# Side sums ahead of the tap products, the product under them, another tail order and another operation order on VectorE

## The chip, the cores and the metric

The kernel runs on the 8 cores of one Trainium2 chip, each core with 4 of the 32 images and no exchange between cores. The metric is the device time of the slowest core in microseconds (us). A core has TensorE (PE, matrix products into PSUM), VectorE (DVE), ScalarE (ACT), GpSimd (POOL) and SyncE (SP, which issues the DMAs here). They run their own queues in order and meet at semaphores.

## What is computed

The input is 32 x 64 x 128 x 128 in f32. Cut to what matters:

```
x = x + conv3x3(sign(gn(x)), sign(w0))          # layer 0; gn: group norm, 32 groups
v = gn(x)
h = w_in @ v                                    # 64 -> 256 channels
h = irfft2(rfft2(8x8 patches of h) * fft)       # a gain per channel and frequency
h = depthwise conv3x3(h, w_dw)
x1, x2 = split(h)                               # 128 + 128 channels
x = x + w_out @ (gelu(x1) * x2)                 # layer 1
```

## The kernel before

An image is cut into 16 strips of 8 rows; a core has N = 64 strips. The main loop runs over steps t = 0 to 67, a pipeline over the strips. In step t, TensorE mixes the channels of strip t in the frequency domain (`mix`, two halves q, into `mixed_h`), goes back to pixels for strip t - 1 (`pixels`, four groups of products into the single bank `fresh`, copied out by ScalarE's `keep_pixels`), starts the taps of strip t - 3 (`start_taps`: two columns of the three of the first channel half, from rows that SyncE copied into `band`), turns and transforms strip t + 1 (`turn`, `spectrum`), projects strip t - 4 (`project`) and runs layer 0's convolution for strip t + 19 (`conv`). `turn`, `spectrum`, `project`, `conv` and the side sums share one PSUM bank, `side`, in a fixed order of uses (`bank_uses`): each waits until the one before has been emptied, mostly by ScalarE.

The side sums are the statistics of the two group norms. Once per image `sums_mean` adds channel sums over a group (the mean of layer 0), `own_mean` and `own_var` do the same for the mean and the variance of layer 1. They are products with a 128 x 128 matrix `average` and 1 or 8 columns.

VectorE adds the depthwise taps of strip t - 3 that TensorE leaves (`add_taps`): three operations on the first channel half ("A" in `ORDER`, sums[0], the last of them written to `gate`) and seven on the second ("B", sums[1], the last written to `second`). Each waits for the one before it on the same half. The first B waits for ScalarE's `seed`, which writes the first tap of the second half; `seed` of the next strip waits for the last B of this one. TensorE's `start_taps` of the next strip waits for the last A. ScalarE's `multiply` makes a ninth tap's product, which GpSimd's `join` adds to `second`; GpSimd's `gate_part` multiplies by the GELU and `residual` adds the projection to x. GpSimd's `frame` multiplies by the gains for one half of a strip.

The last strips (from TAIL = N - 4 on) take all three tap columns on TensorE, and have seven B operations and no A. For them, `gelu` reads sums[0] and `start_taps` waits for the GELU of the strip before.

Ahead of the loop the x of two images is loaded, 16 x-tiles and more, the convolution of the first 19 strips is done (`first_conv`), and the first norm's statistics are made.

Of the kernel before, what the change touches and what calls it, by code (L numbers as in the profile page):

```python
# [14 lines left out]
HID = 128  # L15
# [24 lines left out]
FIRST_FRAMES = 3  # L40
WEIGHT_LOADS = 6

# [7 lines left out]
ADDED_TAP = 8  # L50
ORDER = "BBBBBABABA"

# [33 lines left out]
def side_work(t):  # L86

    out = {}
    if real(t + STEP_LEAD):
        out["step"] = t + STEP_LEAD  # L90
    if t == 1:
        out["stats"] = (FIRST_STATS,)
    elif t == 0:
        out["stats"] = (FIRST_STATS - 2, FIRST_STATS - 1)
    elif t % 2 == 0 and t + STAT_LEAD < N:
        out["stats"] = ((t + STAT_LEAD) // 2,)
    if t % 2 == 1 and t + SIGN_LEAD < N:
        out["sign"] = (t + SIGN_LEAD) // 2
    if (t + SIGN_LEAD) % STRIPS == 0 and t + SIGN_LEAD < N:
        out["mean"] = (t + SIGN_LEAD) // STRIPS  # L100
    if t + CONV_LEAD < N:
        out["conv"] = t + CONV_LEAD
    if t + CONV_LEAD - 1 < N:
        out["moments"] = t + CONV_LEAD - 1
    if (t + 2) % STRIPS == 0 and t + 2 < N:
        out["spread"] = (t + 2) // STRIPS
    return out


def bank_uses():  # L110

    order = [(-1, name) for name in ("M0", "G", "M1", "T", "S0", "S1", "D")]
    for t in range(N + 4):
        work = side_work(t)
        for name, there in (("T", "step" in work), ("D", "step" in work), ("M", "mean" in work),
                            ("S0", "spread" in work), ("P", t >= 4), ("C", "conv" in work),
                            ("S1", "spread" in work)):
            if there:
                order.append((t, name))
    return {use: n + 1 for n, use in enumerate(order)}  # L120
# [10 lines left out]
def preact_layers(nc, x, w0, w_in, w_dw, w_band, fft, w_out, square, pick, out):  # L131
    ctx = ExitStack()
    with ctx:
# [3 lines left out]
        def sem(name):  # L137
            return ctx.enter_context(nc.semaphore(name))
# [53 lines left out]

        first_weights = sem("first_weights")
        weights_in = sem("weights_in")
# [79 lines left out]
        def _(sp):  # L274
# [31 lines left out]
            for g in range(STRIPS // 2):  # L306
                load(g)
            sp.dma_start(sq[:, :, :], square).then_inc(first_weights, 16)
            sp.dma_start(w0_sb, w0).then_inc(first_weights, 16)
            for dst, src in ((pick_sb, pick), (fft_sb, fft), (w_out_sb[:, :], w_out), (w_in_sb[:, :], w_in),  # L310
                             (w_dw_sb[:, :, :], w_dw.rearrange("(c p) t -> p c t", p=HID)), (w_band_sb[0:3 * QUAD, :], w_band)):
                sp.dma_start(dst, src).then_inc(weights_in, 16)
# [32 lines left out]
        def _(pool):  # L345
# [47 lines left out]
            for t in range(N + 4):  # L393
                work = side_work(t)
                if real(t - 4) and t - 4 < LAST:
                    join(t - 4)
                    gate_part(t - 4)
                if real(t) and t >= FIRST_FRAMES:
# [5 lines left out]
                if "conv" in work:  # L404
                    conv_part(work["conv"], t)
                if "spread" in work:
                    spread_part(work["spread"], USES[t, "S1"])

        @block.scalar
        def _(act):  # L410
# [129 lines left out]
            for g in range(STRIPS // 2):  # L540
                stat_part(g)
            act.wait_ge(first_weights, 16 * 2)
            nc.scalar.activation(w_conv[:, :], w0_sb, ACT.Sign).then_inc(conv_signs, 1)
            mean_part(0)
            act.wait_ge(pool_cleared, 7)
# [15 lines left out]
            for t in range(N + 4):  # L561
# [7 lines left out]
                if real(t - 1):  # L569
                    keep_pixels(t - 1, 0, 0)  # L570
                if "step" in work:
                    keep_turned(USES[t, "T"])
# [6 lines left out]
                if "step" in work:  # L579
                    keep_spectrum(work["step"], USES[t, "D"])  # L580
                if "mean" in work:
                    mean_part(work["mean"])
                if real(t - 1):
# [3 lines left out]
                if real(t - 1):  # L587
                    keep_pixels(t - 1, 1, 1)
                if real(t - 3):
                    multiply(t - 3)  # L590
                if real(t) and t and t % RING == 0:
# [7 lines left out]
                if "sign" in work:  # L599
                    sign_part(work["sign"])  # L600
                if "spread" in work:
                    variance_part(USES[t, "S1"])

        @block.tensor
        def _(pe):
# [19 lines left out]
            def conv(bank, m):  # L625

                _, s = place(m)
                pe.wait_ge(signed, min(m // 2 + 1 + m % 2, STRIPS // 2 * (m // STRIPS + 1)))
                row = 1 + PAIRS * s
# [11 lines left out]
            def turn(n, use):  # L641
                side_bank(use)
                x1_ready(pe, n)
                for r in range(PAIRS):
                    last = nc.tensor.transpose(side[:, 128 * r:128 * r + 128], strip_x(n)[:, r, :], ident)  # L645
                last.then_inc(side_full, 1)
# [8 lines left out]
            def mix(n, q):  # L655
                u = 2 * n + q
                pe.wait_ge(side_free, USES[n - STEP_LEAD, "D"])
                if u - 1 < 2 * FIRST_FRAMES:
                    pe.wait_ge(framed, u)
                else:  # L660
                    pe.wait_ge(copied, u - 2 * FIRST_FRAMES)
# [6 lines left out]
            def pixels(n, q, c):  # L668
                u = 2 * n + q
                pe.wait_ge(framed, u + 1)  # L670
                pe.wait_ge(kept, 4 * n + 2 * q + c)
# [5 lines left out]
            def pe_taps(n, q, rows, columns):  # L677

                pe.wait_ge(band_in[n % BAND_RING], 192 * (n // BAND_RING + 1))
                for dx in range(columns):  # L680
# [39 lines left out]

            pe.wait_ge(first_weights, 16 * 2)
            sums_mean(0, USES[-1, "M0"])
            pe.wait_ge(weights_in, 16 * WEIGHT_LOADS)
            side_bank(USES[-1, "G"])
            nc.tensor.matmul(side[:, 0:2 * HID], pick_sb, fft_sb, start=True, stop=True).then_inc(side_full, 1)
            pe.wait_ge(conv_signs, 1)
# [5 lines left out]
            for m in range(STRIPS - 1):  # L732
                first_conv(m)
            sums_mean(1, USES[-1, "M1"])
            first_conv(STRIPS - 1)
# [8 lines left out]
            for t in range(N + 4):  # L744
# [3 lines left out]
                if real(t - 1):  # L748
                    pixels(t - 1, 0, 0)
                if real(t - 3) and t - 3 < LAST:  # L750
                    start_taps(t - 3)
# [6 lines left out]
                if "step" in work:  # L758
                    spectrum(USES[t, "D"])
                if "mean" in work:  # L760
                    sums_mean(work["mean"], USES[t, "M"])
                if "spread" in work:
                    own_mean(work["spread"], USES[t, "S0"])
                if real(t - 1):
# [3 lines left out]
                if real(t - 1):  # L768
                    pixels(t - 1, 1, 1)
                if "conv" in work:  # L770
                    side_bank(USES[t, "C"])
                    conv(side[:, :], work["conv"]).then_inc(side_full, 1)
                if "spread" in work:
                    own_var(work["spread"], USES[t, "S1"])
                if t - 2 == LAST:
# [7 lines left out]
        def _(dve):  # L783
            nc.vector.memset(plane[:, :, :, 0:1], 0.0).then_inc(vector_cleared, 1)
            nc.vector.memset(plane[:, :, :, W + 1:W + 2], 0.0).then_inc(vector_cleared, 1)
            dve.wait_ge(first_weights, 16 * 2)
            dve.wait_ge(weights_in, 16 * WEIGHT_LOADS)
            for dy in range(3):
                last = nc.vector.tensor_copy(blocks[QUAD * dy:QUAD * dy + QUAD, :],
                                             ident[QUAD * dy:QUAD * dy + QUAD, QUAD * dy:QUAD * dy + QUAD])  # L790
            last.then_inc(vector_cleared, 1)
            dve.wait_ge(vector_cleared, 3)
            nc.vector.tensor_tensor(diagonals[0:3 * QUAD], blocks[0:3 * QUAD].unsqueeze(1).broadcast_to([3 * QUAD, 12, QUAD]),
                                    w_band_sb[0:3 * QUAD].unsqueeze(2).broadcast_to([3 * QUAD, 12, QUAD]),
                                    ALU.mult).then_inc(diagonals_done, 1)
            dve.wait_ge(side_full, USES[-1, "G"])
            nc.vector.tensor_copy(gains[:, :], side[:, 0:2 * HID]).then_inc(side_free, 1)

            def conv_moments(m):
# [55 lines left out]
            def first_add(m):  # L855
                dve.wait_ge(first_full, m + 1)
                nc.vector.tensor_tensor(flat(strip_x(m)), first_bank[m % 4], flat(strip_x(m)), ALU.add).then_inc(first_x1, 1)

            first_add(0)
            for m in range(1, STRIPS):  # L860
                first_add(m)
                conv_moments(m - 1)
            conv_moments(STRIPS - 1)
            aggregate(0)
# [6 lines left out]
            for t in range(N + 4):  # L871
                work = side_work(t)
                if t < FIRST_FRAMES:
                    frame(t, 0)
                    frame(t, 1)
                if "spread" in work:
                    aggregate(work["spread"])
                add_taps(t - 3, 0, 2)
                if "moments" in work:
                    conv_moments(work["moments"])  # L880
                add_taps(t - 3, 2, 6)
                if "spread" in work:
                    spread_part(work["spread"], USES[t, "S0"])
                add_taps(t - 3, 6, 14)

# [87 lines left out]
```

## Time and profile before

| | before |
|---|---|
| median of 3 runs | 987.66 us |
| profiled execution | 987.73 us |
| its span, slowest of 8 cores | 985.9 us (the fastest core 981.0) |
| TensorE busy | 919.1 us, 93% |
| VectorE busy | 842.7 us, 85% |
| GpSimd busy | 723.3 us, 73% |
| ScalarE busy | 695.4 us, 71% |
| chain that ended last | GpSimd 64%, issue 21%, TensorE 9% |

Busy time is the share in which an engine works; for TensorE the ends of products are modelled. What a wait is worth is read from the timeline of a step.

### The profile page before, as it was taken

How to read it: one execution, taken by the hardware profiler on the slowest of the kernel's cores; microseconds unless marked ns; L12 is line 12 of the kernel's file. 1: busy time of each engine (PE TensorE's matmuls, PEld its weight loads, DVE VectorE, ACT ScalarE, POOL GpSimd, SP SyncE). 2: the span in 40 equal slices, each digit the busy share in tenths (PEclk: the TensorE clock that was granted, in tenths of full speed). 3: DMA queues.
4: the chain of work that ended last, by engine and by line, in shares of the span. 5: the costliest groups of instructions: out<-in, count | busy, mean ns of one | idle time of the engine just before them, and what ended most of it. 6: DMA issues, size and time to landing. Idle time of an engine off the chain costs nothing.

```text
span 985.9 us, 18673 instructions; the slowest of 8 cores (981.0 to 985.9 us)
## 1 busy us (share of the span) xinstructions
PE 919.1 (93%) x6814; PEld 530.0 (54%) x6814; DVE 842.7 (85%) x753; ACT 695.4 (71%) x1018; POOL 723.3 (73%) x379
## 2 busy tenths in 40 slices
PE   0889999999999999999999999999999999999975
PEld 0246555555556555655555565556555555566521
DVE  0563999989889998998889999999999999999866
ACT  3735877877687778777767777777677777777632
POOL 0002688878888898888789888988788888888752
PEclk9999999999999999999999999999999999999977
DMA  9908667877677888576667665575566666665651
GB/s 195 220 3 187 139 154 171 187 163 164 154 165 163 175 188 176 129 166 147 138 140 172 150 148 133 124 159 134 118 144 153 152 141 148 140 151 133 141 136 33
DMA packets 123550, 146.24 MB, mean 148 GB/s; under 512 B 16500, under 2 KB 98628, under 8 KB 123460
## 3 DMA queue, kind: packets, MB, share of 16 engines
q1 hardware_dynamic: 123460, 145.04, 66.2%
q8 instruction: 56, 0.92, 0.4%
q14 instruction: 34, 0.28, 0.1%
HBM read 25.96 MB, written 16.78 MB: 43 GB/s over the span
## 4 chain that ended last, share of the span: by engine, by line
POOL 64%; issue 21%; PE 9%; SPq 2%; DVE 1%; ACT 1%; DMA 1%; POOLq 0%; ACTq 0%; DVEq 0%
POOL filtered L369 22%; POOL second L376 14%; POOL gate L382 14%; POOL X L386 8%; POOL X L390 6%; PE sums L682 2%; PE fresh L673 2%; SPq L304 2%; PE sums L635 1%; PE sums L631 1%; PE mixed_h L664 1%; DVE sums L851 1%; DMA w_band_sb<-in_w_band 1%; PE side L651 0%; PE side L707 0%
## 5 line engine op out<-in xcount | busy, mean ns | idle before, releaser
L851 DVE SCALAR_TENSOR_TENSOR sums<-plane,w_dw_sb,sums 128x1024 f32<-128x1024 f32 (+1 forms) x510 | 632.0, 1273 | 85.1 <-ACT sums L511 76.7
L673 PEld LDWEIGHTS fresh<-sq,filtered 128*128 128x128 f32 x2048 | 247.8, 191 | 99.8 <-issue 93.8
L673 PE MATMUL fresh<-sq,filtered 128*128 128x128 f32 x2048 | 294.6, 287 | 4.6 <-ACT plane L489 3.8
L369 POOL TENSOR_TENSOR filtered<-copied_h,gains 128x1024 f32<-128x1024 f32 x122 | 289.7, 2374 | 4.2 <-PE fresh L673 2.5
L682 PE MATMUL sums<-band,diagonals 96*32 96x512 f32 x2064 | 241.0, 609 | 11.8 <-DVE gate L851 5.6
L489 ACT COPY plane<-fresh 128x512 f32<-128x512 f32 x256 | 151.1, 590 | 61.1 <-PE fresh L673 51.8
L386 POOL TENSOR_TENSOR X<-projected,X 128x512 f32<-128x512 f32 x63 | 81.0, 1286 | 147.2 <-ACT projected L538 147.2
L382 POOL TENSOR_TENSOR gate<-second,gate 128x1024 f32<-128x1024 f32 x63 | 148.8, 2361 | 10.0 <-ACT gate L526 0.8
L376 POOL TENSOR_TENSOR second<-product,second 128x1024 f32<-128x1024 f32 x63 | 150.6, 2391 | 0.9 <-ACT product L516 0.9
L664 PE MATMUL mixed_h<-w_in_sb,spectra 64*128 64x256 f32 x1024 | 145.2, 402 | 1.0 <-DVE filtered L826 1.0
L478 ACT COPY copied_h<-mixed_h 128x1024 f32<-128x1024 f32 x122 | 122.8, 1006 | 32.8 <-PE mixed_h L664 32.8
L682 PEld LDWEIGHTS sums<-band,diagonals 96*32 96x32 f32 x2064 | 61.6, 111 | 143.3 <-issue 122.7
L664 PEld LDWEIGHTS mixed_h<-w_in_sb,spectra 64*128 64x128 f32 x1024 | 88.2, 186 | 38.4 <-issue 29.5
L459 ACT COPY turned<-side 128x512 f32<-128x512 f32 x64 | 37.5, 586 | 88.8 <-PE side L645 88.8
L851 DVE SCALAR_TENSOR_TENSOR second<-plane,w_dw_sb,sums 128x1024 f32<-128x1024 f32 (+1 forms) x65 | 81.7, 1259 | 0.1
L390 POOL TENSOR_TENSOR X<-from_side,X 128x512 f32<-128x512 f32 x45 | 58.3, 1295 | 30.5 <-ACT from_side L455 30.5
L851 DVE SCALAR_TENSOR_TENSOR gate<-plane,w_dw_sb,sums 128x1024 f32<-128x1024 f32 x60 | 76.5, 1275 | 0.0
L516 ACT ACTIVATE product<-plane,w_dw_sb 128x1024 f32<-128x1024 f32 x64 | 73.7, 1152 | 0.0
L707 PE MATMUL side<-gate,w_out_sb 128*64 128x512 f32 x252 | 68.8, 624 | 3.6 <-POOL gate L382 1.7
L511 ACT ACTIVATE sums<-plane,w_dw_sb 128x1024 f32<-128x1024 f32 x64 | 71.5, 1117 | 0.6 <-DVE second L851 0.2
L538 ACT COPY projected<-side 128x512 f32<-128x512 f32 x63 | 36.9, 586 | 46.6 <-PE side L707 46.6
L651 PE MATMUL side<-sq,turned 128*128 128x128 f32 x512 | 67.8, 275 | 0.2 <-ACT stat L435 0.2
(82 smaller groups left out, 709.7 us busy)
## 6 DMA issues: line engine op xcount, KB each, us to landing
band<-plane SPq DMA_DIRECT2D x768, 130.0 KB, 2.5
X<-in_x SPq DMA_DIRECT2D x64, 256.0 KB, 5.8
result<-X SPq DMA_DIRECT2D x126, 128.0 KB, 2.5
stat_x<-in_x SPq DMA_DIRECT2D x32, 256.0 KB, 6.7
filtered<-in_w SPq DMA_DIRECT2D x1, 288.0 KB, 7.2
sq<-in_square SPq DMA_DIRECT2D x1, 256.0 KB, 7.0
result<-X SPq DMA_DIRECT2D x4, 64.0 KB, 2.1
w_in_sb<-in_w_in SPq DMA_DIRECT2D x1, 128.0 KB
```

What stands on the lines that cost most here:

```text
L369: nc.gpsimd.tensor_tensor(filtered[:, u % UNITS, :, :], copied_h[:, u % 2, :, :], gains[:, :].unsqueeze(1).broadcast_to([128, 4, 2 * HID]) ...
L376: nc.gpsimd.tensor_tensor(second[:, :, :], product[:, :, :], second[:, :, :], ALU.add).then_inc(joined, 1)
L382: nc.gpsimd.tensor_tensor(g, flat(second[:, :, :]), g, ALU.mult).then_inc(gated, 1)
L386: nc.gpsimd.tensor_tensor(flat(strip_x(n)), projected[:, :], flat(strip_x(n)), ALU.add).then_inc(result_done, 1)
L390: nc.gpsimd.tensor_tensor(flat(strip_x(m)), from_side[:, :], flat(strip_x(m)), ALU.add).then_inc(x1_done, 1)
L478: nc.scalar.copy(copied_h[:, u % 2].rearrange("p a b -> p (a b)"), mixed_h[:, :, :, :].rearrange("p a b c -> p (a b c)")).then_inc(copied, 1)
L489: nc.scalar.copy(plane[:, c, top:top + 4, 1:W + 1], fresh[:, :, :]).then_inc(kept, 1)
L516: nc.scalar.activation(product[:, :, :], window(n, 1, ADDED_TAP, 0, PS), ACT.Copy, scale=w_dw_sb[:, 1, ADDED_TAP:ADDED_TAP + 1]).then_inc( ...
L664: last = nc.tensor.matmul(mixed_h[:, p, i, :], spectra[64 * p:64 * p + 64, n % 2, 2 * q + i, :], w_in_sb[64 * p:64 * p + 64, :], start=Tru ...
L673: last = nc.tensor.matmul(fresh[:, r, :], filtered[:, u % UNITS, 2 * (r % 2) + r // 2, HID * c:HID * c + HID], to_pixels, start=True, stop ...
L682: last = nc.tensor.matmul(rows[QUAD * g:QUAD * g + QUAD], diagonals[0:3 * QUAD, 4 * dx + g, :], band[0:3 * QUAD, n % BAND_RING, g, 4 * q:4 ...
L851: nc.vector.scalar_tensor_tensor(out=goes, in0=window(n, c, tap, row, rows), scalar=w_dw_sb[:, c, tap:tap + 1], in1=there, op0=ALU.mult, o ...
```

## The change

The side sums move on all engines: TensorE's come in front of `start_taps`, and the spread's work is spread over three steps (VectorE's `aggregate` in the first, `own_mean` in the second, `own_var` in the third) instead of one. ScalarE does `multiply` right after the side sums' reads, ahead of `keep_turned`, and no longer at the end of the step. The order of the taps is "BBBBABBBAA", so that the second half closes with the eighth and not the ninth of the ten operations (the moments come as one more among them). In step 64 `start_taps` goes behind all the pixel groups. Several waits that other waits cover are left out. At the start, `average` is loaded alone and first, `ident` and the two transform matrices last; the product for the gains and VectorE's diagonals go behind the fourth and fifth convolution.

```diff
-ORDER = "BBBBBABABA"
+ORDER = "BBBBABBBAA"
...
-    if (t + 2) % STRIPS == 0 and t + 2 < N:
-        out["spread"] = (t + 2) // STRIPS
+
+    for name, ahead in (("together", 3), ("spread_mean", 2), ("spread", 1)):
+        if (t + ahead) % STRIPS == 0 and t + ahead < N:
+            out[name] = (t + ahead) // STRIPS
...
                 if real(t - 1):
                     keep_pixels(t - 1, 0, 0)
+                if "mean" in work:
+                    mean_part(work["mean"])
+                if "spread" in work:
+                    variance_part(USES[t, "S1"])
+                if real(t - 3):
+                    multiply(t - 3)
                 if "step" in work:
                     keep_turned(USES[t, "T"])
...
             def mix(n, q):
                 u = 2 * n + q
-                pe.wait_ge(side_free, USES[n - STEP_LEAD, "D"])
+                if q == 0:
+
+                    pe.wait_ge(side_free, USES[n - STEP_LEAD, "D"])
                 if u - 1 < 2 * FIRST_FRAMES:
                     pe.wait_ge(framed, u)
-                else:
+                elif q:
                     pe.wait_ge(copied, u - 2 * FIRST_FRAMES)
...
                     pixels(t - 1, 0, 0)
-                if real(t - 3) and t - 3 < LAST:
+                if "mean" in work:
+                    sums_mean(work["mean"], USES[t, "M"])
+                if "spread_mean" in work:
+                    own_mean(work["spread_mean"], USES[t, "S0"])
+                if "spread" in work:
+                    own_var(work["spread"], USES[t, "S1"])
+                if real(t - 3) and t - 3 < LAST and t != N:
                     start_taps(t - 3)
...
                     pixels(t - 1, 1, 1)
+                if t == N:
+                    start_taps(t - 3)
```

On VectorE, in a step of the middle, `sums` is an operation on either half, `second` the last on the second half and `gate` the last on the first. Before:

```order
L851 SCALAR_TENSOR_TENSOR sums<-plane,w_dw_sb,sums 128x1024 x2
L802 BN_STATS moments<-X 128x6
L851 SCALAR_TENSOR_TENSOR sums<-plane,w_dw_sb,sums 128x1024 x6
L851 SCALAR_TENSOR_TENSOR second<-plane,w_dw_sb,sums 128x1024
L851 SCALAR_TENSOR_TENSOR gate<-plane,w_dw_sb,sums 128x1024
```

And on the same engine and step of the change:

```order
L853 SCALAR_TENSOR_TENSOR sums<-plane,w_dw_sb,sums 128x1024 x2
L804 BN_STATS moments<-X 128x6
L853 SCALAR_TENSOR_TENSOR sums<-plane,w_dw_sb,sums 128x1024 x5
L853 SCALAR_TENSOR_TENSOR second<-plane,w_dw_sb,sums 128x1024
L853 SCALAR_TENSOR_TENSOR sums<-plane,w_dw_sb,sums 128x1024
L853 SCALAR_TENSOR_TENSOR gate<-plane,w_dw_sb,sums 128x1024
```

The last operation on the second half has moved one place forward, and one more on the first half stands between it and `gate`.

On TensorE, in the step with the spread's mean before, the product on `mean_var` stands behind the spectrum (`turned`):

```order
L673 MATMUL fresh<-sq,filtered 128x128 x3
L651 MATMUL side<-sq,turned 128x128 [waits side_free]
L651 MATMUL side<-sq,turned 128x128 x3
L611 MATMUL side<-mean_var,sq 128x1 [waits side_free,own_moments]
L673 MATMUL fresh<-sq,filtered 128x128 [waits kept,framed]
```

In the change, on TensorE in the same step, it stands between the first pixel group and the tap products (`band`):

```order
L684 MATMUL fresh<-sq,filtered 128x128 [waits kept,framed]
L684 MATMUL fresh<-sq,filtered 128x128 x3
L615 MATMUL side<-mean_var,sq 128x1 [waits side_free,own_moments]
L694 MATMUL sums<-band,diagonals 32x512 [waits band_in1,tapped]
L694 MATMUL sums<-band,diagonals 32x512 x15
```

The side sum has moved from behind the third user of the bank to ahead of the first in the step, and the second half of the tap products has lost its own wait.

## Rows read from the trace of the kernel before

**Rows 1.** Windows: start:end, length, busy (instructions) by engine, clock, DMA share, GB/s.

```profile
687.06:726.74 39.68, 38.10 (x295) 23.52 (x293) 36.69 (x34) 27.73 (x42) 32.63 (x19) 1.00 0.58 134
505.36:519.33 13.97, 13.95 (x108) 8.15 (x106) 11.36 (x11) 10.82 (x16) 11.93 (x7) 1.00 0.59 136
202.85:218.19 15.34, 14.23 (x110) 8.38 (x108) 14.23 (x13) 11.30 (x20) 11.91 (x7) 1.00 0.84 185
246.20:262.80 16.60, 14.62 (x111) 8.68 (x109) 15.88 (x17) 12.04 (x18) 13.15 (x7) 1.00 0.66 146
726.74:921.46 194.72, 188.98 (x1441) 115.32 (x1441) 186.47 (x152) 142.89 (x203) 159.94 (x76) 1.00 0.63 145
921.46:985.90 64.44, 45.79 (x297) 17.56 (x296) 41.79 (x43) 23.68 (x31) 31.83 (x16) 0.79 0.43 98
```

**Rows 2.** Timeline of TensorE, step 32: start, us, engine, line, operation, [idle before].

```profile
507.51 3.64 PE L682 MATMUL sums<-band,diagonals 96*32 96x512 f32 x32
511.08 0.66 PE L645 MATMUL side<-sq,X 128*128 128x128 f32 x4
...
519.33 0.49 PE L664 MATMUL mixed_h<-w_in_sb,spectra 64*128 64x256 f32 x2
```

**Rows 3.** Timeline of TensorE, steps 11 and 14: the side sums.

```profile
213.39 0.36 PE L611 MATMUL side<-x_sums,sq 128*128 128x8 f32 x2 [1.11 <-ACT spectra L471]
213.60 1.14 PE L673 MATMUL fresh<-sq,filtered 128*128 128x128 f32 x8
...
262.52 0.35 PE L611 MATMUL side<-stat,sq 128*128 128x1 f32 x2 [0.87 <-ACT from_side L455]
```

**Rows 4.** Timeline of all engines around step 32's start.

```profile
504.53 1.15 ACT L516 ACTIVATE product<-plane,w_dw_sb 128x1024 f32<-128x1024 f32 x1
...
505.06 0.38 PE L637 MATMUL side<-signs,w_conv 64*64 64x512 bf16 x1
...
505.58 0.58 ACT L455 COPY from_side<-side 128x512 f32<-128x512 f32 x1
...
508.46 2.40 POOL L376 TENSOR_TENSOR second<-product,second 128x1024 f32<-128x1024 f32 x1
...
511.78 0.59 ACT L459 COPY turned<-side 128x512 f32<-128x512 f32 x1 [1.20 <-PE side L645]
```

**Rows 5.** Timeline of VectorE, step 32: its first and its last operation.

```profile
508.25 2.61 DVE L851 SCALAR_TENSOR_TENSOR sums<-plane,w_dw_sb,sums 128x1024 f32<-128x1024 f32 x2 [2.50 <-ACT sums L511]
...
519.97 1.28 DVE L851 SCALAR_TENSOR_TENSOR gate<-plane,w_dw_sb,sums 128x1024 f32<-128x1024 f32 x1
```

**Rows 6.** Groups by line of 726.7 to 921.4, then the timeline at 908.

```profile
L682 PE MATMUL sums<-band,diagonals 96*32 96x512 f32 x480 | 54.6, 595 | 5.3 <-DVE gate L851 5.2
...
908.55 1.27 DVE L851 SCALAR_TENSOR_TENSOR second<-plane,w_dw_sb,sums 128x1024 f32<-128x1024 f32 x1
908.68 1.15 ACT L516 ACTIVATE product<-plane,w_dw_sb 128x1024 f32<-128x1024 f32 x1
...
909.74 1.27 DVE L851 SCALAR_TENSOR_TENSOR gate<-plane,w_dw_sb,sums 128x1024 f32<-128x1024 f32 x1
909.94 1.12 ACT L511 ACTIVATE sums<-plane,w_dw_sb 128x1024 f32<-128x1024 f32 x1
...
911.09 10.16 DVE L851 SCALAR_TENSOR_TENSOR sums<-plane,w_dw_sb,sums 128x1024 f32<-128x1024 f32 x8
```

**Rows 7.** Timeline of the tail, TensorE and VectorE.

```profile
938.87 8.71 PE L682 MATMUL sums<-band,diagonals 96*32 96x512 f32 x48 [1.78 <-ACT gate L523]
...
947.50 1.16 PE L673 MATMUL fresh<-sq,filtered 128*128 128x128 f32 x8
...
955.37 7.92 DVE L851 SCALAR_TENSOR_TENSOR sums<-plane,w_dw_sb,sums 128x1024 f32<-128x1024 f32 x6 [8.23 <-ACT sums L511]
...
968.57 8.00 DVE L851 SCALAR_TENSOR_TENSOR sums<-plane,w_dw_sb,sums 128x512 f32<-128x512 f32 x12 [3.97 <-ACT sums L511]
```

**Rows 8.** Timeline of TensorE at the start: the first convolution.

```profile
29.23 1.46 PE L631 MATMUL sums<-signs,w_conv 128*128 128x512 bf16 x3
```

More of the change, by code:

```diff
@@ L40 @@
 FIRST_FRAMES = 3
-WEIGHT_LOADS = 6
+WEIGHT_LOADS = 8
 PE_COLUMNS = 2
@@ L114, in bank_uses @@
         work = side_work(t)
-        for name, there in (("T", "step" in work), ("D", "step" in work), ("M", "mean" in work),
-                            ("S0", "spread" in work), ("P", t >= 4), ("C", "conv" in work),
-                            ("S1", "spread" in work)):
+        for name, there in (("M", "mean" in work), ("S0", "spread_mean" in work), ("S1", "spread" in work),
+                            ("T", "step" in work), ("D", "step" in work), ("P", t >= 4), ("C", "conv" in work)):
             if there:
@@ L191, in preact_layers @@
         last_bank = [side, fresh[:, :, :].rearrange("p r w -> p (r w)")]
-        first_weights = sem("first_weights")
+        average_in = sem("average_in")
+        conv_weights = sem("conv_weights")
         weights_in = sem("weights_in")
@@ L307, in _ @@
                 load(g)
-            sp.dma_start(sq[:, :, :], square).then_inc(first_weights, 16)
-            sp.dma_start(w0_sb, w0).then_inc(first_weights, 16)
+            sp.dma_start(average, square[:, 1, :]).then_inc(average_in, 16)
+            sp.dma_start(w0_sb, w0).then_inc(conv_weights, 16)
             for dst, src in ((pick_sb, pick), (fft_sb, fft), (w_out_sb[:, :], w_out), (w_in_sb[:, :], w_in),
-                             (w_dw_sb[:, :, :], w_dw.rearrange("(c p) t -> p c t", p=HID)), (w_band_sb[0:3 * QUAD, :], w_band)):
+                             (w_dw_sb[:, :, :], w_dw.rearrange("(c p) t -> p c t", p=HID)), (w_band_sb[0:3 * QUAD, :], w_band),
+                             (ident, square[:, 0, :]), (sq[:, 2:4, :], square[:, 2:4, :])):
                 sp.dma_start(dst, src).then_inc(weights_in, 16)
@@ L396, in _ @@
                     join(t - 4)
+                if "spread" in work:
+                    spread_part(work["spread"], USES[t, "S1"])
+                if real(t - 4) and t - 4 < LAST:
                     gate_part(t - 4)
@@ L405, in _ @@
                     conv_part(work["conv"], t)
-                if "spread" in work:
-                    spread_part(work["spread"], USES[t, "S1"])
         @block.scalar
@@ L541, in _ @@
                 stat_part(g)
-            act.wait_ge(first_weights, 16 * 2)
+            mean_part(0)
+            act.wait_ge(conv_weights, 16)
             nc.scalar.activation(w_conv[:, :], w0_sb, ACT.Sign).then_inc(conv_signs, 1)
-            mean_part(0)
             act.wait_ge(pool_cleared, 7)
@@ L580, in _ @@
                     keep_spectrum(work["step"], USES[t, "D"])
-                if "mean" in work:
-                    mean_part(work["mean"])
                 if real(t - 1):
@@ L588, in _ @@
                     keep_pixels(t - 1, 1, 1)
-                if real(t - 3):
-                    multiply(t - 3)
                 if real(t) and t and t % RING == 0:
@@ L600, in _ @@
                     sign_part(work["sign"])
-                if "spread" in work:
-                    variance_part(USES[t, "S1"])
         @block.tensor
@@ L627, in conv @@
                 _, s = place(m)
-                pe.wait_ge(signed, min(m // 2 + 1 + m % 2, STRIPS // 2 * (m // STRIPS + 1)))
+                if m < FIRST_CONVS + 2:
+                    pe.wait_ge(signed, min(m // 2 + 1 + m % 2, STRIPS // 2 * (m // STRIPS + 1)))
                 row = 1 + PAIRS * s
@@ L642, in turn @@
                 side_bank(use)
-                x1_ready(pe, n)
+                if n < CONV_LEAD + 2:
+                    x1_ready(pe, n)
                 for r in range(PAIRS):
@@ L669, in pixels @@
                 u = 2 * n + q
-                pe.wait_ge(framed, u + 1)
+                if c == 0:
+                    pe.wait_ge(framed, u + 1)
                 pe.wait_ge(kept, 4 * n + 2 * q + c)
@@ L677, in pe_taps @@
             def pe_taps(n, q, rows, columns):
-                pe.wait_ge(band_in[n % BAND_RING], 192 * (n // BAND_RING + 1))
+                if q == 0:
+                    pe.wait_ge(band_in[n % BAND_RING], 192 * (n // BAND_RING + 1))
                 for dx in range(columns):
@@ L719, in last_project @@
                 last.then_inc(last_projected, 1)
-            pe.wait_ge(first_weights, 16 * 2)
+            pe.wait_ge(average_in, 16)
             sums_mean(0, USES[-1, "M0"])
-            pe.wait_ge(weights_in, 16 * WEIGHT_LOADS)
-            side_bank(USES[-1, "G"])
-            nc.tensor.matmul(side[:, 0:2 * HID], pick_sb, fft_sb, start=True, stop=True).then_inc(side_full, 1)
             pe.wait_ge(conv_signs, 1)
@@ L733, in _ @@
                 first_conv(m)
+                if m == 3:
+                    pe.wait_ge(weights_in, 16 * WEIGHT_LOADS)
+                    side_bank(USES[-1, "G"])
+                    nc.tensor.matmul(side[:, 0:2 * HID], pick_sb, fft_sb, start=True, stop=True).then_inc(side_full, 1)
             sums_mean(1, USES[-1, "M1"])
@@ L749, in _ @@
                     pixels(t - 1, 0, 0)
-                if real(t - 3) and t - 3 < LAST:
+                if "mean" in work:
+                    sums_mean(work["mean"], USES[t, "M"])
+                if "spread_mean" in work:
+                    own_mean(work["spread_mean"], USES[t, "S0"])
+                if "spread" in work:
+                    own_var(work["spread"], USES[t, "S1"])
+                if real(t - 3) and t - 3 < LAST and t != N:
                     start_taps(t - 3)
@@ L759, in _ @@
                     spectrum(USES[t, "D"])
[L760 to L763, printed above, removed]
                 if real(t - 1):
@@ L772, in _ @@
                     conv(side[:, :], work["conv"]).then_inc(side_full, 1)
-                if "spread" in work:
-                    own_var(work["spread"], USES[t, "S1"])
                 if t - 2 == LAST:
@@ L785, in _ @@
             nc.vector.memset(plane[:, :, :, W + 1:W + 2], 0.0).then_inc(vector_cleared, 1)
[L786 to L797, printed above, removed]
             def conv_moments(m):
@@ L857, in first_add, with keep_weights @@
                 nc.vector.tensor_tensor(flat(strip_x(m)), first_bank[m % 4], flat(strip_x(m)), ALU.add).then_inc(first_x1, 1)
+            def keep_weights():
+                dve.wait_ge(weights_in, 16 * WEIGHT_LOADS)
+                for dy in range(3):
+                    last = nc.vector.tensor_copy(blocks[QUAD * dy:QUAD * dy + QUAD, :],
+                                                 ident[QUAD * dy:QUAD * dy + QUAD, QUAD * dy:QUAD * dy + QUAD])
+                last.then_inc(vector_cleared, 1)
+                dve.wait_ge(vector_cleared, 3)
+                nc.vector.tensor_tensor(diagonals[0:3 * QUAD], blocks[0:3 * QUAD].unsqueeze(1).broadcast_to([3 * QUAD, 12, QUAD]),
+                                        w_band_sb[0:3 * QUAD].unsqueeze(2).broadcast_to([3 * QUAD, 12, QUAD]),
+                                        ALU.mult).then_inc(diagonals_done, 1)
+                dve.wait_ge(side_full, USES[-1, "G"])
+                nc.vector.tensor_copy(gains[:, :], side[:, 0:2 * HID]).then_inc(side_free, 1)
             first_add(0)
@@ L862, in _ @@
                 conv_moments(m - 1)
+                if m == 4:
+                    keep_weights()
             conv_moments(STRIPS - 1)
@@ L875, in _ @@
                     frame(t, 1)
-                if "spread" in work:
-                    aggregate(work["spread"])
                 add_taps(t - 3, 0, 2)
@@ L880, in _ @@
                     conv_moments(work["moments"])
[L881 to L884, printed above, removed]
+                if "spread_mean" in work:
+                    spread_part(work["spread_mean"], USES[t, "S0"])
+                if "together" in work:
+                    aggregate(work["together"])
+                add_taps(t - 3, 2, 14)
             for q in range(2):
```

## The prediction

> **What bounds the kernel now.** I read the windows table first, by stretches cut at the start of a step's first product. The reader is to see that an ordinary step of the middle takes 13.97 us and TensorE is busy for 13.95 of them, with 11.36 on VectorE, 10.82 on ScalarE and 11.93 on GpSimd [rows 1]. The timeline of that step says why a wait less brings nothing there: from the tap products at 507.51 to the next step's first product at 519.33 TensorE's groups follow one another without a gap that another engine ends [rows 2]. The chain of waits names GpSimd with 64%, but GpSimd has idle time in each step, and it follows TensorE's projection.
>
> Three stretches are not bound like that. In a step with a side sum, 15.34 us pass (the channel sums) or 16.60 us (the spread's two sums) instead of 13.97 [rows 1]. In the last 15 full steps, which have no convolution ahead, the mean step is 194.72 / 15 = 12.98 us, and TensorE waits 5.3 us in all for VectorE's last operation, so its own step is (194.72 - 5.3) / 15 = 12.63 [rows 1, 6]. The last 64.44 us run TensorE at a mean granted clock of 0.79 and 45.79 us busy [rows 1].
>
> **The fewer waits.** Ten or so semaphore waits per step go, all of them on things that are long done. In a step where TensorE has no gap [rows 2] they cost nothing now; I take 0. The bound from above is the part of the step in which TensorE is not busy, 13.97 - 13.95 = 0.02 us by 41 steps, 0.8 us [rows 1].
>
> **The side sums.** Now the channel-sum product waits for ScalarE to empty the one side bank of the spectra: 1.11 us of idle time ahead of it at 213.39. The product itself holds the queue for 213.60 - 213.39 = 0.21 us [rows 3]. Moved in front of the tap products, it finds a bank that was emptied early in the step, since the copy out of the convolution starts at 505.58 and the tap products at 507.51 [rows 2, 4]; and 3.57 us of tap products stand between it and the next user (507.51 to 511.08 in the step shown, [rows 2]), in which ScalarE's small reads fit. So such a step costs 13.97 + 0.22. Gain (15.34 - 13.97 - 0.22) = 1.15, two times: 2.3 us. The spread had both its sums in one step, with 0.87 us of waiting ahead of the second [rows 3]; now they are in two, and VectorE's aggregate in a third. Each sum costs 0.22, and the aggregate delays VectorE by about 0.5 us (a short operation of 0.58 us, less the overlap of 0.09 that rows on VectorE show), under which the first sum hides: 0.45 + 0.22 = 0.67. Gain 16.60 - 13.97 - 0.67 = 1.96, two times: 3.9 us. The third spread falls at the end of the convolutions: its three steps take 39.68 us [rows 1], and would take three of VectorE's new steps (12.73, below) with 0.5 and 0.4 for the small operations: 39.1. Gain 0.6. GpSimd's root (three tiny operations, an estimated 1 us) goes ahead of its gate product; that it is hidden I take from GpSimd's 11.93 busy us in a step of 13.97 [rows 1].
>
> **VectorE's new order.** Ten operations per strip, seven on the second half (B), three on the first (A). An operation on the same half as the one just ahead of it waits for it. Rows show what that costs: six in a row on one half take 7.92 us, so (7.92 - 1.29) / 5 = 1.33 from start to start [rows 7], while the last two (second half, then first) start 909.74 - 908.55 = 1.19 apart [rows 6]. Now four such pairs stand in a strip, afterwards six: 2 x 0.14 = 0.27 us more for VectorE (with the moments between the second and third, three and five). Against it stands that the second half ends one operation earlier, so the seeding copy on ScalarE can run under the last two operations on the first half.
>
> In the last 15 steps VectorE's step would then be 6 x 1.33 + 4 x 1.19 = 12.73 us, if the seed is there in time. It is now late because ScalarE does the product first: pixels' copy, product at 908.68 (1.15 us), seed at 909.94, VectorE at 911.09 [rows 6]. With the product gone from there the seed starts at about 908.7 and ends at 909.8, before VectorE's last operation has ended at 911.01. So VectorE bounds these steps at 12.73, above TensorE's 12.63. Gain 15 x (12.98 - 12.73) = 3.8 us.
>
> A rule of the Trainium skill speaks otherwise. Its page "VectorE: DVE Perf Modes", section "The DRAIN you can't avoid", holds that a semaphore between chained operations costs nothing extra, since each drains anyway; by it the pairs are free and the step is TensorE's 12.63. This case's rows do not agree (1.33 against 1.19 us), and I go by them; what the rule would give is the first rival.
>
> In the ordinary step the margin is thin. VectorE starts at 508.25, after ScalarE's seed, ends at 519.97 + 1.28 = 521.25, and TensorE would take the next taps at 521.48 anyway [rows 5]. The last convolution product ends at 505.44, but the copy of it starts only at 505.58, behind the product of 504.53 [rows 4]. Without that product it starts up to 0.1 us earlier, so VectorE ends 0.27 - 0.11 = 0.16 later, at 521.41. The tap products keep 0.07 us. I take 0; should the signal need 0.1 us, 24 to 41 steps lose up to 0.16 each, 6.6 us at the most.
>
> **The product under the taps.** ScalarE does it between the first pixel copy and the copy of the turned strip, where it now waits 1.20 us for TensorE [rows 4]. It needs GpSimd's join, which ends at 508.46 + 2.40 = 510.86, so it runs from 510.9 to 512.05, and the copy at 511.78 slips by 0.2 us [rows 4]. Behind it stands the second copy of the mixed strip, which waits for TensorE until 512.85: some 0.3 us of slack. Cost 0; without this cover, the slip beyond 0.3 us is paid in each step.
>
> **The tail.** In step 64 the tap products of strip 61 now wait for a GELU, run 8.71 us (half of it at the lower of the two clock levels, 1.2 GHz), and hold back the four pixel groups until 947.50; ScalarE's seed waits for these, and VectorE idles 8.23 us to 955.37, and 3.97 us to 968.57 [rows 7]. After the change the pixel groups go first. I walk the chain: VectorE ends strip 61 about 1 us earlier; the pixel groups run from 936 to 946 behind the join (ends 940.7) and the gate (943.2) of GpSimd; taps of strip 61 from about 946.8 to 954.5 (half at the low clock); GELU to 955.6, gate to 958.1, VectorE's last operation on strip 62 to 959.4; taps of strip 62 to 961.1, projection and its copy to 963.1; seed of strip 63 to 964.1, VectorE at 964.3 instead of 968.57. Gain 4.3 us. If the taps of strip 61 run at the full clock, it is 7.7; if the last taps come late behind the rows that SyncE copies once the taps of strip 61 have ended (some 9 us of issues and landing after 954.5), or idle time lowers the clock again, 1, and at worst a loss of 2.
>
> **The start.** The convolution starts at 29.23 now [rows 8]. The average alone lands earlier, the first sum goes out ahead of the sign of the weights, and a product of about 1.2 us goes behind the fourth convolution, where it costs 0.5. I take 0.6 - 0.5 = 0, between -1 and +1. VectorE's 1.5 us for the diagonals fall in the convolution's stretch, where four banks cover it.
>
> **Sum.** 2.3 + 3.9 + 0.6 + 3.8 + 4.3 = 14.9 us off the profiled execution's 987.73 (span 985.9), which is 0.07 above the median of 987.66: 972.8, said as 973.
>
> **Rivals.** (1) Operations on one half in a row cost nothing: the last 15 steps gain 15 x (12.98 - 12.63) = 5.3 instead of 3.8, and with the tail at its best (7.7) the time is 968. Against it: the two spacings. (2) The tail gives nothing, because the clock drops while the pixel groups trickle: 977. For it: the mean granted clock is already 0.79 in that stretch. (3) The thin margin is not there, each ordinary step loses up to 0.16 us: 973 + 6.6 = 979.5. For it: 0.07 us is less than I can read. (4) Slower: ScalarE's product waits for GpSimd's join and holds up the turned strip, whose spectrum and projection GpSimd's next join waits for in turn, a ring. It decides where the slip exceeds the 0.3 us of slack by more than 14.9 / 61 = 0.25 us in each step; with 0.6 us beyond the slack the time is 973 + 61 x 0.6 = 1010. Against it: the join starts right behind the convolution's addition at a fixed 3.1 us of the step. (5) The waits and side sums do nothing, because something else in those steps was late: 973 + 6.2 = 979. Against it: the 1.11 us stand directly at the product.
>
> **How the numbers follow.** Forecast 0.55, (1) 0.10, (2) 0.13, (3) 0.12, (4) 0.04, (5) 0.06. The range from 968 to 980 leaves (4) out and part of (1). Faster by over 2% (what a measurement of this kernel tells from no change) means under 967.9: 0.10, from (1) with the best tail. Slower by over 2% is (4) at its full size: 0.02. Within: 0.88.
>
> **What would show it.** In the profile after: steps with the channel sums at 14.2 us; no idle time ahead of the side products; the last 15 steps at 12.73 us with VectorE without a gap and TensorE waiting 0.1 us for it in each; ordinary steps still at 13.97, and 14.0 to 14.1 if the margin is missed; VectorE's start on the last strip 4 us nearer to the last full step's start. It is wrong if ScalarE's copy of the turned strip starts over 0.5 us later in the step, or if the last stretch, from the last step's start, is not under 61 us.

## The result, and the profile after

The median of the changed kernel is 975.49 us against 987.48 us of the kernel before beside it (5 runs each). The ratio is 0.9881, with an interval from 0.9866 to 0.9897: 12 us or 1.2% faster, within the 2% of the forecast "same", and 2.5 us above the forecast 973. The span of the slowest core is 974.5 us (core 7) instead of 985.9 (core 5): 11.4 us less. One run of each five (1039.88 and 1060.83 us) came in a slower state of the chip and does not enter the ratio.

In each profile the slowest core is read, and these are two different cores. The steps between the start and the tail can be compared all the same: but for single longer ones that differ from core to core, they repeat to 0.01 us. The start and the tail differ between the cores by 1 to 4 us, so there the mean of all eight cores is given as well.

The page of the kernel after, its first part and the largest groups (line, engine, operation, count, then busy us, mean ns, and the idle time ahead with what ended it):

```profile
span 974.5 us, 18335 instructions; the slowest of 8 cores (970.9 to 974.5 us)
...
PE 915.4 (94%) x6814; PEld 530.9 (54%) x6814; DVE 855.5 (88%) x753; ACT 703.1 (72%) x1018; POOL 723.2 (74%) x379
...
PE 39%; POOL 34%; issue 12%; DVE 7%; SPq 3%; ACT 3%; DMA 2%; POOLq 0%; ACTq 0%; DVEq 0%
...
L853 DVE SCALAR_TENSOR_TENSOR sums<-plane,w_dw_sb,sums 128x1024 f32<-128x1024 f32 (+1 forms) x510 | 637.0, 1273 | 55.4 <-ACT sums L515 47.9
```

VectorE's idle time ahead of its tap operations has fallen to 55.4 us (85.1 before), its busy time has grown from 842.7 to 855.5 though it does the same 753 operations. 338 instructions fewer run, the waits among them: some 5 per step, where the prediction spoke of ten or so.

The windows table of the kernel after, cut at the starts of steps as [rows 1] is (start:end, length, busy time and instructions of PE, PEld, DVE, ACT and POOL, clock, DMA share, GB/s):

```profile
500.34:514.31 13.97, 13.95 (x108) 8.16 (x106) 12.31 (x11) 11.34 (x16) 11.91 (x7) 1.00 0.59 136
202.45:216.54 14.09, 14.07 (x109) 8.37 (x107) 13.21 (x12) 11.31 (x19) 11.94 (x7) 1.00 0.89 189
230.51:274.49 43.98, 42.22 (x322) 24.90 (x320) 42.44 (x38) 33.37 (x49) 36.54 (x22) 1.00 0.78 172
159.44:174.43 14.99, 14.02 (x107) 8.34 (x106) 14.08 (x13) 11.45 (x16) 11.90 (x7) 1.00 0.68 153
682.07:721.08 39.01, 37.96 (x294) 23.51 (x292) 37.71 (x35) 28.65 (x41) 32.63 (x19) 1.00 0.60 136
721.08:911.86 190.78, 188.99 (x1441) 115.34 (x1440) 187.59 (x151) 143.66 (x203) 160.06 (x76) 1.00 0.65 148
911.86:974.50 62.64, 44.57 (x297) 19.25 (x296) 42.46 (x43) 23.06 (x30) 31.82 (x16) 0.83 0.44 101
```

The first row is an ordinary step, the second the step with the channel sums, the third the three steps of one spread (13 to 15), the fifth the three steps of the last spread, the sixth the 15 last full steps, the seventh the tail. The same three steps of the kernel before, 13 to 15, are this row of its windows table:

```profile
232.15:276.76 44.61, 42.52 (x321) 24.98 (x319) 40.68 (x39) 33.12 (x51) 36.62 (x22) 1.00 0.79 173
```

Where the 11.4 us of span lie:

| stretch | before | after | gain | forecast |
|---|---|---|---|---|
| two steps with channel sums | 2 x 15.34 | 2 x 14.09 | 2.5 | 2.3 |
| two spreads, three steps each | 2 x 44.61 | 2 x 43.98 | 1.3 | 3.9 |
| third spread | 39.68 | 39.01 | 0.7 | 0.6 |
| 15 last full steps | 194.72 | 190.78 | 3.9 | 3.8 |
| tail | 64.44 | 62.64 | 1.8 | 4.3 |
| ordinary step | 13.97 | 13.97 | 0 | 0 |
| the rest, start included | | | 1.2 | 0 |

The second spread is counted like the first (44.57 and 43.99 us). The rest is what is left of 11.4, and the starts of the steps account for nearly all of it. The first step starts 1.4 us earlier, at 62.34 instead of 63.76, and the first four steps are 0.3 shorter. Two longer steps of the kernel before (22 and 24, 14.36 us each) are ordinary now, 0.8. Against that, step 4 takes 14.30 us on all eight cores instead of 13.97, and step 8 takes 14.99 on core 7 (14.39 on core 5, at most 14.04 on the others). Step 8 is the fourth row above; in it the tap products wait 0.95 us for the band's rows:

```profile
162.62 1.45 PE L694 MATMUL sums<-band,diagonals 96*32 96x512 f32 x9 [0.95 <-DMA band<-plane]
```

### The profile page after: what moved, and what is told of

Read it like the earlier page. It is cut to its first block, busy times and chain, and to the rows that moved or that the text cites. A ratio compares the mean times of both kernels' runs of the same rounds, so it can differ in the third digit from the quotient of the medians.

```text
span 974.5 us, 18335 instructions; the slowest of 8 cores (970.9 to 974.5 us)
## 1 busy us (share of the span) xinstructions
PE 915.4 (94%) x6814; PEld 530.9 (54%) x6814; DVE 855.5 (88%) x753; ACT 703.1 (72%) x1018; POOL 723.2 (74%) x379
## 4 chain that ended last, share of the span: by engine, by line
PE 39%; POOL 34%; issue 12%; DVE 7%; SPq 3%; ACT 3%; DMA 2%; POOLq 0%; ACTq 0%; DVEq 0%
POOL filtered L372 14%; PE fresh L684 10%; PE sums L694 9%; POOL gate L385 8%; POOL second L379 8%; PE mixed_h L674 5%; DVE sums L853 5%; PE side L719 3%; POOL X L389 2%; PE side L641 2%; PE side L659 2%; POOL X L393 2%; PE side L637 2%; SPq L306 2%; PE side L653 1%
## 5 line engine op out<-in xcount | busy, mean ns | idle before, releaser
L853 DVE SCALAR_TENSOR_TENSOR sums<-plane,w_dw_sb,sums 128x1024 f32<-128x1024 f32 (+1 forms) x510 | 637.0, 1273 | 55.4 <-ACT sums L515 47.9
L694 PE MATMUL sums<-band,diagonals 96*32 96x512 f32 x2064 | 234.7, 595 | 7.6 <-DVE gate L853 4.2
L520 ACT ACTIVATE product<-plane,w_dw_sb 128x1024 f32<-128x1024 f32 x64 | 73.8, 1153 | 41.2 <-POOL second L379 41.2
L530 ACT ACTIVATE gate<-gate 128x1024 f32<-128x1024 f32 x60 | 63.2, 1053 | 14.5 <-DVE gate L853 13.9
```

The costliest lines, as they stand in the source:

```text
L694: last = nc.tensor.matmul(rows[QUAD * g:QUAD * g + QUAD], diagonals[0:3 * QUAD, 4 * dx + g, :], band[0:3 * QUAD, n % BAND_RING, g, 4 * q:4 ...
L853: nc.vector.scalar_tensor_tensor(out=goes, in0=window(n, c, tap, row, rows), scalar=w_dw_sb[:, c, tap:tap + 1], in1=there, op0=ALU.mult, o ...
```

## The experiments

None was run. What follows is read from the two executions alone. It compares one kernel with another in which several things changed together, so a cause is called shown only where a row names it, and what would need a run of its own is listed as open at the end.

## Why the prediction was right, and where it missed

**The ordinary step: right.** It takes 13.97 us as before, with TensorE busy for 13.95. The waits that went bought nothing that can be seen in a stretch where TensorE has no gap. The thin margin of the forecast (0.07 us for VectorE's end) held: in step 33 VectorE ends at 515.12 + 1.28 = 516.40, and the tap products start at 516.46. The third rival, which lost up to 0.16 us in each of these steps, did not come. Step 4 alone lost 0.33 us, with a gap of 0.27 inside its tap products, and its cause was not found.

**The channel sums: right.** The product stands at the front and TensorE does not wait for ScalarE any more. The forecast step was 14.2 us, the measured one 14.09: the product costs 0.12 us there, not the 0.21 that [rows 3] show between two starts.

**VectorE's order and the last 15 steps: right.** These steps take 190.78 / 15 = 12.72 us; 12.73 was forecast. TensorE's wait ahead of the tap products, 5.3 us in these 15 steps before [rows 6], is 1.3 us now, 0.09 in each:

```profile
L694 PE MATMUL sums<-band,diagonals 96*32 96x512 f32 x480 | 54.6, 595 | 1.3
```

The timeline of VectorE in one of them, after:

```profile
720.75 1.28 DVE L853 SCALAR_TENSOR_TENSOR sums<-plane,w_dw_sb,sums 128x1024 f32<-128x1024 f32 x1
722.07 1.28 DVE L853 SCALAR_TENSOR_TENSOR gate<-plane,w_dw_sb,sums 128x1024 f32<-128x1024 f32 x1
723.27 8.97 DVE L853 SCALAR_TENSOR_TENSOR sums<-plane,w_dw_sb,sums 128x1024 f32<-128x1024 f32 x7
732.27 1.28 DVE L853 SCALAR_TENSOR_TENSOR second<-plane,w_dw_sb,sums 128x1024 f32<-128x1024 f32 x1
733.47 1.28 DVE L853 SCALAR_TENSOR_TENSOR sums<-plane,w_dw_sb,sums 128x1024 f32<-128x1024 f32 x1
```

The last two operations on the first half, of which the second waits for the first, start 722.07 - 720.75 = 1.32 us apart; the next strip's first operation follows after 723.27 - 722.07 = 1.20, without a gap: the seed is there. VectorE has taken TensorE's place as what bounds these steps, at 0.1 us above TensorE's own 12.63. The first rival would have given 12.63 and 190.78 - 15 x 12.63 = 1.3 us less over the stretch; the measured spacing decides against it here. That rival's rule is of the Trainium skill, "VectorE: DVE Perf Modes", section "The DRAIN you can't avoid": a semaphore after each of the chained operations costs nothing extra.

**The product under the tap products: right.** ScalarE waits there for GpSimd's join, 41.2 us in all, without holding TensorE: the ordinary step is unchanged. This row is of the list of waits of the kernel after (engine and line, what it waited for, us in total, times, longest):

```profile
ACT product L520 <- POOL second L379: 41.2, 57, 2.5
```

The ring of the fourth rival is there as a wait, but its slack was enough. In the ordinary step the copy of the turned strip starts 506.92 - 500.34 = 6.58 us into the step, 0.16 later than before (511.78 - 505.36 = 6.42, [rows 1, 4]); 0.2 was forecast. The copy behind it still starts at 7.49, with 0.35 us of idle time left ahead of it:

```profile
506.92 0.57 ACT L463 COPY turned<-side 128x512 f32<-128x512 f32 x1
507.83 1.01 ACT L482 COPY copied_h<-mixed_h 128x1024 f32<-128x1024 f32 x1 [0.35 <-PE mixed_h L674]
```

**The spread: the term was mis-sized.** The forecast said of each spread "0.45 + 0.22 = 0.67" over ordinary steps, and a gain of 1.96; the gain was 44.61 - 43.98 = 0.63. The step behind it that failed: the sum of these two spreads has the aggregate and the two products, and no term for VectorE's three small operations on the mean (0.4 us is put down for them in the third spread alone). They now stand between its first taps. The timeline of VectorE in step 14, after, has one that does not:

```profile
250.48 0.14 DVE L814 TENSOR_SCALAR stat<-side 128x1 f32<-128x1 f32 x1
250.54 0.15 DVE L816 TENSOR_TENSOR stat<-side,mean_var 128x1 f32<-128x1 f32 x1
250.72 1.83 DVE L818 SCALAR_TENSOR_TENSOR stat<-stat,mean_var 128x1 f32<-128x1 f32 x1
252.47 6.31 DVE L853 SCALAR_TENSOR_TENSOR sums<-plane,w_dw_sb,sums 128x1024 f32<-128x1024 f32 x5
```

One element per partition, 1.83 us. Before, all four of these operations took 0.22 us (this row gives the durations in ns: lowest, median, highest):

```profile
L816 DVE SCALAR_TENSOR_TENSOR stat<-stat,mean_var x4: 219/220/220, 59.5 to 711.3; 128x1 f32<-128x1 f32 x4
```

The same line after has 219 to 1845 ns:

```profile
L818 DVE SCALAR_TENSOR_TENSOR stat<-stat,mean_var x4: 219/1024/1845, 58.1 to 700.3; 128x1 f32<-128x1 f32 x4
```

What held it is seen on GpSimd's timeline at the same time, first for step 14, then for step 30 (where the operation starts at 476.56 and takes 1.84), then for step 46 (where it takes 0.22):

```profile
250.17 2.36 POOL L385 TENSOR_TENSOR gate<-second,gate 128x1024 f32<-128x1024 f32 x1
...
476.04 2.35 POOL L385 TENSOR_TENSOR gate<-second,gate 128x1024 f32<-128x1024 f32 x1
...
697.97 2.39 POOL L379 TENSOR_TENSOR second<-product,second 128x1024 f32<-128x1024 f32 x1
700.50 2.37 POOL L385 TENSOR_TENSOR gate<-second,gate 128x1024 f32<-128x1024 f32 x1
```

In step 14 VectorE's operation ends at 252.55 and GpSimd's at 252.53; in step 30 at 478.40 and 478.39. In step 46 VectorE's starts at 700.35, just as GpSimd's ends (700.36), and is over before the next at 700.50 has got far. So a VectorE operation with both its inputs in SBUF lasted until GpSimd's running operation, also with two SBUF inputs, had ended. The neighbours in the same rows, which read `side` or `sums` in PSUM, were not held, nor was the aggregate in step 13, which has one input in SBUF and stands inside the same operation of GpSimd:

```profile
236.15 2.37 POOL L385 TENSOR_TENSOR gate<-second,gate 128x1024 f32<-128x1024 f32 x1
236.54 0.59 DVE L810 BATCH_NORM_AGGREGATE mean_var<-moments 128x2 f32<-128x96 f32 x1
```

Before, the operation stood at a place of the step at which GpSimd was idle. These rows are of step 14 of the kernel before, on both engines:

```profile
254.18 2.36 POOL L369 TENSOR_TENSOR filtered<-copied_h,gains 128x1024 f32<-128x1024 f32 x1
257.49 0.22 DVE L816 SCALAR_TENSOR_TENSOR stat<-stat,mean_var 128x1 f32<-128x1 f32 x1
259.85 1.29 POOL L386 TENSOR_TENSOR X<-projected,X 128x512 f32<-128x512 f32 x1 [3.31 <-ACT projected L538]
```

The eight cores agree. The 16 operations of steps 14 and 30 after took 1.82 to 1.88 us, and each ended 0.015 to 0.020 us after GpSimd's. The other 16 after and all 32 before took 0.22.

The 1.6 us it lost make VectorE's end late in step 14, and the tap products of step 15 wait for it: they start 3.67 us into the step instead of 2.15, of which the product ahead of them is some 0.2.

```profile
262.67 3.64 PE L694 MATMUL sums<-band,diagonals 96*32 96x512 f32 x32 [1.34 <-DVE gate L853]
```

So step 15 takes 15.49 us where 13.97 + 0.22 was forecast; that is 1.3 of the gain that did not come. Step 14, with the aggregate's delay, takes 14.50 us: 0.53 over the ordinary step instead of 0.45.

The third spread agrees: there the operation was not held, and the gain was 0.7 where 0.6 was forecast.

**The tail: right as far as VectorE's start, wrong behind it.** The tap products of strip 61 go behind the pixel groups, the seeds come early, and VectorE starts its last strip 953.59 - 911.86 = 41.7 us after the last full step's start, where it was 968.57 - 921.46 = 47.1: 5.4 us earlier, more than the 4.3 that were forecast. But the end moved by only 1.8 us, and the prediction's own sign of being wrong came: the last stretch is 62.64 us and not under 61. On the mean of the eight cores VectorE's start is 4.3 us earlier (45.28 and 40.99) and the last stretch 1.2 us shorter (62.64 and 61.42); the tap products of strip 61 took 5.36 to 8.71 us before, 8.71 on the core that was read, and 5.36 to 5.48 now.

The walk to VectorE's start was right in part by luck. The second rival's mechanism came: TensorE's gaps between the pixel groups grew, the granted clock fell to 0.51 there, and a group took 1.97 or 2.05 us instead of 1.16 (the second of these 1.51 to 2.05 on the eight cores). So the tap products of strip 61 start 938.90 - 911.86 = 27.0 us into the tail, 1.7 later than walked (946.8 - 921.46 = 25.3). But they run at nearly full clock, 5.48 us instead of 7.7, and end 32.5 us into the tail where 33.0 was walked. Two of the four pixel groups, then the windows of the groups and of the last tap products (the clock is the figure 0.51 and 0.61):

```profile
928.81 1.97 PE L684 MATMUL fresh<-sq,filtered 128*128 128x128 f32 x8 [1.22 <-ACT plane L493]
933.01 2.05 PE L684 MATMUL fresh<-sq,filtered 128*128 128x128 f32 x8 [2.23 <-ACT plane L493]
...
928.81:938.90 10.09, 7.86 (x28) 5.53 (x28) 7.62 (x6) 2.80 (x4) 5.98 (x4) 0.51 0.50 114
956.51:965.04 8.53, 8.53 (x48) 2.16 (x48) 7.59 (x12) 0.88 (x1) 2.20 (x1) 0.61 0.08 18
```

The timeline of the tail after, on all engines:

```profile
914.19 5.36 PE L694 MATMUL sums<-band,diagonals 96*32 96x512 f32 x48
...
938.90 5.48 PE L694 MATMUL sums<-band,diagonals 96*32 96x512 f32 x48
...
953.59 8.00 DVE L853 SCALAR_TENSOR_TENSOR sums<-plane,w_dw_sb,sums 128x512 f32<-128x512 f32 x12 [3.71 <-ACT sums L515]
...
956.51 8.61 PE L694 MATMUL mixed_h<-band,diagonals 96*32 96x512 f32 x48 [4.60 <-DMA band<-plane]
...
965.04 1.08 PE L719 MATMUL side<-gate,w_out_sb 128*64 128x512 f32 x4
966.17 0.59 ACT L542 COPY projected<-side 128x512 f32<-128x512 f32 x1 [8.78 <-PE side L719]
...
966.83 1.27 POOL L389 TENSOR_TENSOR X<-projected,X 128x512 f32<-128x512 f32 x1 [8.12 <-ACT projected L542]
967.36 1.89 DVE L911 TENSOR_TENSOR gate<-second,gate 128x512 f32<-128x512 f32 x2 [3.26 <-ACT gate L536]
```

The last tap products wait 4.60 us for the band's rows, then run 8.61 us (the same count takes 5.36 at full clock, at 914.19; the 5.48 of strip 61 are near it). VectorE, which is done with its taps at 964.10, waits 3.26 us for the GELU behind them: that wait is 3.3 of the 3.6 us that were lost between VectorE's start and the end. The first half of its `gate`, with two inputs in SBUF, is held once more by GpSimd's operation (966.83 to 968.10): it takes 1.29 us on core 7 and 1.28 to 1.31 on the others, the second half 0.68. The rows come late because SyncE may copy the first eight only when the tap products of strip 61, now late, have freed their place, and the last four stand behind these and two stores of the result in its queue. SyncE's wait (us in total, times, longest) and then its issues:

```profile
SPq L294 <- PE sums L694: 11.2, 1, 11.2
...
944.51 6.16 SPq L287 DMA_DIRECT2D band<-plane  x8
950.72 1.34 SPq L330 DMA_DIRECT2D result<-X  x2
952.17 2.43 SPq L287 DMA_DIRECT2D band<-plane  x4
```

The step of the prediction that failed is that its walk ends with VectorE's start on the last strip and lets the end move with it: the last tap products, whose GELU VectorE needs, have no place in the sum. The forecast named the case ("if the last taps come late behind the rows that SyncE copies", "or idle time lowers the clock again, 1"), but did not take it as the likeliest. TensorE idled for 4.60 us ahead of the products, and these ran at a mean granted clock of 0.61. By the rows the clock alone is as long as VectorE's wait: at full clock the products would have ended 8.61 - 5.36 = 3.25 us earlier, an estimate.

**The start.** The first convolution begins at 28.06 instead of 29.23 [rows 8], on another core:

```profile
28.06 1.44 PE L637 MATMUL sums<-signs,w_conv 128*128 128x512 bf16 x3 [2.30 <-ACT signs L453]
```

On the mean of the eight cores it begins 1.0 us earlier (28.71 and 27.71) and the first step of the loop 0.4 us earlier (62.84 and 62.47), within the -1 to +1 that was forecast around 0. That the two cores that are read show 1.4 us there is in part the difference between them.

**The sum.** The two spreads and the tail brought 5.1 us less than forecast. The rest, the channel sums, the third spread and the 15 last steps brought 1.6 more, of which the 1.2 of the rest are in part the difference of two cores. So the total of 11.4 for 14.9 is nearer than its parts.

## What to carry to other kernels

Place small bookkeeping operations by what the other engines do at that moment, not only by what they wait for: an operation that takes 0.22 us took 1.83 where it had come to stand under GpSimd's long operation. When a group of products is moved later, follow what its end frees, on the DMA queue too: the tail gained 5.4 us at VectorE's start and gave 3.6 of them back, most of it behind rows that could be copied only later and products at the lower clock that followed the gap. Follow a chain to the end of the program, and not to the start of its last strip. Where one engine bounds a stretch by 0.1 us, count the spacings of its operations by whether each waits for the one just ahead (1.32 us) or not (1.19 to 1.20).

## What was not expected of the hardware

A VectorE operation on one element per partition with both inputs in SBUF ran 1.83 and 1.84 us when it started inside a GpSimd operation with two SBUF inputs, and ended within 0.02 us of that operation's end; on the seven other cores the same operation of step 14 took 1.82 to 1.88 us. Where no operation of GpSimd was running, before the change, it took 0.22 us on every core. The Trainium skill, "VectorE: DVE Perf Modes", section "Two Vector instructions with no wait between them", speaks of a second SBUF read interface of VectorE that is shared with GpSimd; the two timelines agree with that, but no run here moves the one operation and leaves all else as it is.

## What stays open

Not tried: the spread with VectorE's small operation ahead of the first taps or at a place where GpSimd is idle, which by the rows above should bring back some 1.3 us per spread; the kernel after with the tap products of strip 61 at their old place and all else as it is; each of the other edits alone. That GpSimd's operation is what held VectorE's is a reading of two profiles, borne out on all eight cores; that the late band rows and the lower clock are the tail's missing gain, and how it divides between them, is a reading too. Neither is shown by an experiment.
